# First attention on eight cores: scores of one head on both halves of the partitions, and weight casts spread over the pairs of heads

**Profiler page.** How to read it: one execution, slowest core, us unless ns; L and a number is a source line. 1 busy time by engine, 2 the same in 40 slices (tenths; PEclk the granted TensorE clock), 3 DMA queues, 4 the chain that set the end, 5 groups by cost and what they waited for, 6 DMA issues and landing times.

```text
span 2525.4 us, 29580 instructions; the slowest of 8 cores (2442.2 to 2525.4 us)
## 1 busy us (share of the span) xinstructions
PE 1643.0 (65%) x9067; PEld 717.5 (28%) x9067; DVE 1294.6 (51%) x1825; ACT 1174.0 (46%) x1773; POOL 246.5 (10%) x280
## 2 busy tenths in 40 slices
PE   0674766656666956688682777677789564878730
PEld 0231212111212333255451331111223331555420
DVE  1543467656767775133335745555666851323234
ACT  0564589968888701011110248787897410111100
POOL 1001000000000003211111200000000022111123
PEclk9896888978888977799895896788899776989875
DMA  6060459940000002289997431111110022699968
GB/s 175 0 192 8 70 60 109 109 67 9 9 1 1 1 34 104 90 294 321 320 297 221 150 68 42 42 38 38 67 63 5 34 92 100 215 324 333 321 214 275
DMA packets 84777, 310.31 MB, mean 123 GB/s; under 512 B 10512, under 2 KB 13072, under 8 KB 71634
## 3 DMA queue, kind: packets, MB, share of 16 engines
q0 software_dynamic: 37008, 181.85, 28.9%
q1 hardware_dynamic: 45314, 118.18, 13.6%
q10 hardware_dynamic: 2304, 8.39, 1.0%
HBM read 257.82 MB, written 104.40 MB: 143 GB/s over the span
## 4 chain that ended last, share of the span: by engine, by line
PE 44%; DMA 17%; issue 15%; DVE 11%; ACT 10%; another core or an unknown queue 1%; SPq 1%; ACTq 0%; POOL 0%; DVEq 0%; POOLq 0%
DMA arA<-xs 10%; PE psB L748 7%; PE psA L783 4%; PE psB L1033 4%; PE psA L869 3%; PE psB L883 3%; ACT arC L1225 3%; PE psB L842 3%; PE psA L944 2%; PE psA L1012 2%; PE psB L783 2%; DMA arD<-ys,posu 2%; PE psA L828 2%; DMA ys<-arA 2%; ACT arD L1151 2%
## 5 line engine op out<-in xcount | busy, mean ns | idle before, releaser
L1225 ACT ACTIVATE arC<-psA 128x1024 bf16<-128x1024 f32 (+1 forms) x320 | 272.7, 901 | 68.1 <-PE psA L1012 35.2
L1672 DVE TENSOR_TENSOR arD<-arC,arA 128x1024 bf16<-128x1024 bf16 (+1 forms) x320 | 189.4, 611 | 193.3 <-ACT arC L1225 149.2
L1180 ACT ACTIVATE arA<-psA,b1all 128x256 bf16<-128x256 f32 x184 | 76.7, 470 | 440.7 <-PE psA L869 440.4
L783 PE MATMUL psA<-arA 64*128 64x512 bf16 x684 | 178.2, 431 | 120.4 <-ACT arD L1151 120.4
L1568 DVE COPY arA<-psB 128x1024 f32<-128x1024 f32 x92 | 112.7, 1225 | 231.6 <-PE psB L883 223.1
L1151 ACT ACTIVATE arD<-psA 128x1024 bf16<-128x1024 f32 x171 | 175.0, 1023 | 101.9 <-PE psA L783 78.3
L1033 PE MATMUL psB<-arD,arC 128*128 128x512 bf16 (+3 forms) x640 | 205.1, 409 | 25.1 <-DVE arD L1672 24.9
L748 PE MATMUL psB<-xnT,arC 128*128 128x512 bf16 x768 | 191.4, 397 | 37.2 <-DMA arC<-w_inT_t 37.2
L1421 DVE TENSOR_REDUCE Sa<-xn_tok 128x1 f32<-128x1024 f32 x128 | 156.0, 1219 | 87.0 <-ACT xn_tok L1157 87.0
L1012 PE MATMUL psA<-arA,arC 64*128 64x512 bf16 (+3 forms) x640 | 129.7, 397 | 81.6 <-ACT arC L1225 76.5
L1421 DVE TENSOR_REDUCE Sa<-arC 128x1 f32<-128x1024 f32 x128 | 155.1, 1211 | 18.3 <-ACT arC L1157 18.3
(11 more groups left out here) (297 smaller groups left out, 2740.8 us busy)
## 6 DMA issues: line engine op xcount, KB each, us to landing
ys<-arA SPq DMA_DIRECT2D x92, 512.0 KB
arA<-xs SPq DMA_DIRECT2D x46, 512.0 KB
w_b<-W_t POOLq DMA_DIRECT2D x2, 8192.0 KB, 126.1
xs<-arC SPq DMA_DIRECT2D x1, 11776.0 KB, 38.4
stream<-x ACTq DMA_DIRECT2D x16, 512.0 KB, 15.3
arA<-tbl SPq DMA_DIRECT2D x8, 1024.0 KB, 5.6
out<-stream SPq DMA_DIRECT2D x16, 512.0 KB, 4.3
arC<-w_inT_t POOLq DMA_DIRECT2D x24, 256.0 KB, 7.8
```

The costliest lines, as they stand in the source:

```text
L783: mm = e.matmul(abank(2 * v + h)[:, ts(mc, 512)], qkb[hs, p % 2, 0, ts(qt)], qkb[hs, p % 2, 1, ts(2 * half + mc, 512)], start=True, stop=True)
L1225: e.activation(ering[:, r % 3, :, a:512], sbank(n)[:, :, a:512], AF.Exp, bias=-CSTAB, scale=0.125).then_inc(sm["b_exp"], 1)
L1672: e.tensor_tensor(pring[:, r % 4, :, a:512], ering[:, r % 3, :, a:512], ebv(g, x0, 512 - a), Alu.mult).then_inc(sm["b_mul"], 1)
```

**Starting point.**

| what | value |
|---|---|
| median time | 2504.76 us (2504.34 to 2554.9, 3 runs) |
| profiled execution's own time, its span | 2527.89 us, 2525.4 us |
| spans of the cores | 2442.2 to 2525.4 us |
| busy in the span | PE 65%, DVE 51%, ACT 46%, POOL 10% |
| first scores of the first attention to its last | 277.4 to 873.8 us |
| the two casts of 8192 KB each, issue to landing | 126.1 us (median) |

**Task.**

```python
x_proj = (layernorm(x) @ w_in.T + b_in).reshape(b, l, 16, 192)
q, k, v = jnp.split(x_proj, 3, axis=-1)
att = jnp.einsum('blhd,bmhd->blmh', q, k) * scale     # 2048 x 2048 scores a head
att = jax.nn.softmax(att, axis=2)
opt = jnp.einsum('blmh,blhd->blhd', att, v).reshape(b, l, d)
x = x + opt @ w_out.T + b_out
...
h = gelu(einsum('bsd,edh->bseh', x, W1) + b1); y = einsum('bseh,ehd->bsed', h, W2) + b2
```

**Modification.** Each pair's queries and the odd 512-column chunks of its keys are also copied by DMA to the opposite half of the partitions (`qswap`, `kswap`). A head's two score matmuls of a step then use the two halves, and each head's bank waits for its own release, three exponentials back. A projection is cut into four parts of two matmuls, one behind each head of two steps; an output projection into two parts of four. The first exponential of a step waits for the earlier one into the same scratch. The casts of the experts' weights are issued one expert (two DMAs of 1024 KB) a pair; those of the shared expert follow the last. The output projection's weights are loaded in three parts, since the copies use their place.

```diff
+    swp = [cb(arB, 0, [3072]), cb(arB, 3072, [3072]), cb(arC, 0, [3072])]
+    def qswap(p):
+        return swp[2 if p == 7 else p % 2][:, 0:2048]
+    def kswap(p):
+        return swp[2 if p == 7 else p % 2][:, 2048:3072]
...
-        if p < 7 and w >= 8 and w % 2 == 0:
-            return [("proj", p + 1, (w - 8) // 2)]
+        if p < 7 and w >= 9 and w % 2 == 1:
+            return [("proj", p + 1, (w - 9) // 2)]
...
+        for p in range(8):                        # SyncE's queue
+            e.wait_ge(sm["a_pj"], A_INDEX[("proj", p, 3)] + 1)
+            if p == 0:
+                e.wait_ge(sm["p_tbl"], 4)
+            if 2 <= p < 7:
+                e.wait_ge(sm["a_qk"], 64 * (p - 1))
+            for h in range(2):
+                e.dma_start(qswap(p)[other, :], qkb[own, p % 2, 0, :]
+                            ).then_inc(sm["d_swap"], 16)
+            e.wait_ge(sm["a_pj"], A_INDEX[("proj", p, 7)] + 1)
+            for h in range(2):
+                e.dma_start(kswap(p)[other, :]..., qkb[own, p % 2, 1, :]...
+                    ).then_inc(sm["d_swap"], 16)
...
+        def cast(p):                              # GpSimd's queue
+            e.wait_ge(sm["a_qk"], 64 * p + 2)
+            for d_, s_ in [(W1_b, W1t), (W2_b, W2t)]:
+                e.dma_start(d_[p], s_[p]).then_inc(sm["d_ffn_cast"], 16)
         for j in range(24):
+            if j >= 9 and j % 3 == 0:
+                cast(j // 3 - 3)
...
-                e.dma_start(woa, WoutT.rearrange("a p c -> p a c")
+                e.dma_start(woa[:, 6:8, :],
+                            WoutT[6:8].rearrange("a p c -> p a c")
-            if j == 11:
-                for d_, s_ in [(W1_b, W1t), (Ws1_b, Ws1t), (W2_b, W2t),
-                               (Ws2_b, Ws2t)]:
-                    e.dma_start(d_, s_).then_inc(sm["d_ffn_cast"], 16)
+        cast(5)
+        for p in (5, 6):
+            a = 18 - 3 * p
+            e.wait_ge(sm["a_qk"], 64 * (p + 1))
+            e.dma_start(woa[:, a:a + 3, :], ...)
+            cast(p + 1)
+        for d_, s_ in [(Ws1_b, Ws1t), (Ws2_b, Ws2t)]:
+            e.dma_start(d_, s_).then_inc(sm["d_ffn_cast"], 16)
...
         for v in range(256):                      # TensorE
             if v % 32 == 0:
                 e.wait_ge(sm["a_pj"], A_INDEX[("proj", p, 7)] + 1)
+                e.wait_ge(sm["d_swap"], 64 * (p + 1))
-            if v >= 1:
-                e.wait_ge(sm["a_exp"], 2 * v - 1)
-            for mc in range(2):
-                for h in range(2):
-                    hs = slice(64 * h, 64 * h + 64)
-                    mm = e.matmul(abank(2 * v + h)[:, ts(mc, 512)],
-                                  qkb[hs, p % 2, 0, ts(qt)],
-                                  qkb[hs, p % 2, 1, ts(2 * half + mc, 512)],
-                                  start=True, stop=True)
-                    if mc == 1:
-                        mm.then_inc(sm["a_qk"], 1)
-            for kind, p, i in a_jobs(v):
-                job(kind, p, i)
+            for h in range(2):
+                if 2 * v + h >= 3:
+                    e.wait_ge(sm["a_exp"], 2 * v + h - 2)
+                e.matmul(abank(2 * v + h)[:, 0:512],
+                         qkb[own, p % 2, 0, ts(qt)],
+                         qkb[own, p % 2, 1, ts(2 * half, 512)],
+                         start=True, stop=True)
+                e.matmul(abank(2 * v + h)[:, 512:1024],
+                         qswap(p)[other, ts(qt)],
+                         kswap(p)[other, ts(half, 512)],
+                         start=True, stop=True).then_inc(sm["a_qk"], 1)
+                if p < 7 and v % 32 >= 8:
+                    q = 2 * (v % 2) + h
+                    job("proj", p + 1, (v % 32 - 8) // 2, (2 * q, 2 * q + 2))
+                elif jobs and jobs[0][0] == "out":
+                    job(*jobs[0], (4 * h, 4 * h + 4))
+            if jobs and jobs[0][0] in ("ratio", "spread"):
+                job(*jobs[0])
...
             if h == 0:                            # ScalarE
+                if v >= 1:
+                    e.wait_ge(sm["a_exp"], 2 * v - 1)
                 e.activation(escr, abank(u), AF.Exp, ...)
```

More of the change, by code:

```diff
@@ L119, in build_nc @@
         "p_silu0", "p_silu1", "p_sq", "p_stat", "p_tbl", "p_texp", "p_zero",
-        "d_prow",
+        "d_prow", "d_swap",
     )}
@@ L487, in sync_prog @@
                     ).then_inc(sm["d_zero"], 16)
+        for p in range(8):
[5 more added lines that the diff above has]
+            for h in range(2):
+                own = slice(64 * h, 64 * h + 64)
+                other = slice(64 - 64 * h, 128 - 64 * h)
+                e.dma_start(qswap(p)[other, :], qkb[own, p % 2, 0, :]
+                            ).then_inc(sm["d_swap"], 16)
+            e.wait_ge(sm["a_pj"], A_INDEX[("proj", p, 7)] + 1)
+            for h in range(2):
+                own = slice(64 * h, 64 * h + 64)
+                other = slice(64 - 64 * h, 128 - 64 * h)
+                e.dma_start(kswap(p)[other, :].rearrange(
+                    "p (a c) -> p a c", a=2),
+                    qkb[own, p % 2, 1, :].rearrange(
+                        "p (a b c) -> p a b c", a=2, b=2)[:, :, 1, :]
+                    ).then_inc(sm["d_swap"], 16)
         sync_ffn(e, 0)
@@ L513, in sync_ffn @@
         e.wait_ge(sm["a_res" if f == 0 else "b_res"], 32 if f == 0 else 16)
-        e.wait_ge(sm["d_ffn_cast"], 64)
+        e.wait_ge(sm["d_ffn_cast"], 288)
         e.dma_start(ws1, Ws1_b).then_inc(sm["d_ws"], 16)
@@ L577, in gpsimd_attn_a @@
             if j == 5:
-                e.dma_start(woa, WoutT.rearrange("a p c -> p a c")
+                e.dma_start(woa[:, 6:8, :],
+                            WoutT[6:8].rearrange("a p c -> p a c")
                             ).then_inc(sm["d_aw"], 16)
-            if j == 11:
-                for d_, s_ in [(W1_b, W1t), (Ws1_b, Ws1t), (W2_b, W2t),
-                               (Ws2_b, Ws2t)]:
-                    e.dma_start(d_, s_).then_inc(sm["d_ffn_cast"], 16)
+        cast(5)
+        for p in (5, 6):
+            a = 18 - 3 * p
+            e.wait_ge(sm["a_qk"], 64 * (p + 1))
+            e.dma_start(woa[:, a:a + 3, :],
+                        WoutT[a:a + 3].rearrange("a p c -> p a c")
+                        ).then_inc(sm["d_aw"], 16)
+            cast(p + 1)
+        for d_, s_ in [(Ws1_b, Ws1t), (Ws2_b, Ws2t)]:
+            e.dma_start(d_, s_).then_inc(sm["d_ffn_cast"], 16)
     def gpsimd_ffn(e, f):
@@ L738, in tensor_attn_a, with job @@
     def tensor_attn_a(e):
-        def job(kind, p, i):
+        def job(kind, p, i, part=(0, 8)):
             k = A_INDEX[(kind, p, i)]
             ps = pjbank(k)
-            if k >= 2:
+            if k >= 2 and part[0] == 0:
                 e.wait_ge(sm["a_pj"], k - 1)
@@ L745, in job @@
                 j, lsub = 3 * p + i // 4, i % 4
-                e.wait_ge(sm["d_win"][j % 6], (j // 6 + 1) * 16)
-                for kk in range(8):
+                if part[0] == 0:
+                    e.wait_ge(sm["d_win"][j % 6], (j // 6 + 1) * 16)
+                for kk in range(*part):
                     mm = e.matmul(ps, wring[:, j % 6, kk, :],
@@ L761, in job @@
                 lt, dc = i // 2, i % 2
-                for pp in range(7):
+                for pp in range(part[0], min(part[1], 7)):
                     e.matmul(ps, vT[:, pp, ts(lt)], woa[:, pp, ts(dc, 512)],
                              start=(pp == 0), stop=False)
-                mm = e.matmul(ps, ones1[:], boutR[0:1, ts(dc, 512)],
-                              start=False, stop=True)
-            mm.then_inc(sm["a_pjm"], 1)
+                if part[1] == 8:
+                    mm = e.matmul(ps, ones1[:], boutR[0:1, ts(dc, 512)],
+                                  start=False, stop=True)
+            if part[1] == 8:
+                mm.then_inc(sm["a_pjm"], 1)
         e.wait_ge(sm["ln_copy"], 16)
@@ L772, in tensor_attn_a @@
             job(kind, p, i)
-        e.wait_ge(sm["d_aw"], 48)
+        e.wait_ge(sm["d_aw"], 32)
         for v in range(256):
@@ L777, in tensor_attn_a @@
                 e.wait_ge(sm["a_pj"], A_INDEX[("proj", p, 7)] + 1)
-            if v >= 1:
-                e.wait_ge(sm["a_exp"], 2 * v - 1)
-            for mc in range(2):
-                for h in range(2):
-                    hs = slice(64 * h, 64 * h + 64)
-                    mm = e.matmul(abank(2 * v + h)[:, ts(mc, 512)],
-                                  qkb[hs, p % 2, 0, ts(qt)],
-                                  qkb[hs, p % 2, 1, ts(2 * half + mc, 512)],
-                                  start=True, stop=True)
-                    if mc == 1:
-                        mm.then_inc(sm["a_qk"], 1)
-            for kind, p, i in a_jobs(v):
-                job(kind, p, i)
+                e.wait_ge(sm["d_swap"], 64 * (p + 1))
+            if v == 7 * 32 + 8:
+                e.wait_ge(sm["d_aw"], 80)
+            jobs = a_jobs(v)
+            for h in range(2):
+                if 2 * v + h >= 3:
```

(5 more changed lines are left out.)

**Estimate beforehand.** ScalarE was taken to pace the first attention, about 597 us of the span. Gains of 38 + 15 + 16 + 4 less costs of 6 gave 67 us off 2505: 2438 us, range 2415 to 2478.

**Effect.** The edit saved 2.8% of the run time.

| | before | changed |
|---|---|---|
| median time, us | 2509.34 (2504.34 to 2587.74, 5 runs) | 2436.12 (2423.75 to 2498.69, 5 runs) |
| profiled execution, us | 2527.89 | 2436.12 |
| ratio, 95% interval | | 0.9718 (0.9665 to 0.9772): 57 to 84 us faster |
| first scores of the attention to its last reciprocal, us | 277.4 to 878.4 | 274.0 to 788.3 |
| from there to the end of the span, us | 1647.0 | 1646.1 |

The last two lines are of the slowest core of each profile. There the attention is 86.7 us shorter, and what follows it takes the same time. Some executions of every kernel run with one die at a lower clock, some per cent longer; the ratio leaves them out.

The account below looks back on a forecast made before the run.

Parts of the forecast that it names:

- The pace: First attention: ScalarE goes from one first exponential to the next in 1.94 us where scores are there in time.
- Projections in pieces: First attention: pieces of two matmuls fit behind each bank, so 0.45 us lost in every second step goes, 38 us.
- Steps without projections: First attention, steps without projections: their small waits for scores go, some 15 us left in the table of waits.
- The stall behind the casts: First attention loop: projection weights queued behind the big casts stopped it for 16.7 us; with one expert per pair this goes.
- Pair 7, 4 us gained: Last pair of the first attention: TensorE is busy 69.45 of 79 us, so the split brings little, 4 us.
- Costs of 6 us: First pair's wait for copied keys, 0 to 5 us, and slow clock rise at pairs' first projections, some 3 us.
- The way to the slower side: First attention: TensorE, with projections in crumbs, is granted the low clock; about 2570 us; chance of slower 0.07.

**Why the prediction was right.**

The forecast was 2438 us and a gain of 67 us; measured were 2436 us and 57 to 84 us. The main cause is the one named: ScalarE, which paces the first attention, no longer waits for scores, but for a moment at each pair's first projections and in pair 7, the last. A pair of heads takes 61.7 us instead of 72.0, and the stall of 16.4 us is gone; in the profiles the attention is 86.7 us shorter.

- **The pace.** The forecast took 1.94 us a step (one tile of 128 queries against half of the keys, for both heads: two exponentials) as ScalarE's own pace. The mechanism is right; the pace itself was a little better, 1.90 us. Over the 224 steps of seven pairs that is some 10 us, which the forecast did not have. The kernel without the copies kept 1.94 to 1.95; why the pace fell is not shown.
- **Projections in pieces, 38 us.** Right in mechanism, low in size. Of a pair's 72.0 us the eight steps without projections took 18.9 (2.36 each) and the 24 others 53.1; the latter now take 46.5, so 6.6 us a pair, and 48 in seven (the first had 7.3). 0.45 us in every second step was read off a stretch at the high clock; the first projections of each pair run at the low clock and cost more. The gain cannot be put down to the pieces alone: with a projection cut in two in the old kernel a pair took 65.7 us, with the copies and the release bank by bank but whole projections 65.1, with both 61.7. Either one brings 6 to 7 of the 10.3 us.
- **Steps without projections, 15 us.** Too low: this term failed in size. It was taken as what was left in the table of waits, and that table understates: it counts a wait from the end of the record before (1.01 to 1.02 us long), but a step's first exponential can start 0.93 us after the start of the one before it (564.21 to 565.14 us in the kernel before), so that each wait costs about 0.09 us more than the table has. Most of these steps ran at the low clock, 2.36 us each, because scores waited for the exponential just ahead of them and then took 1.04 us in place of 0.61; they now take 1.90. Over seven pairs that is 23.5 us (130.0 to 106.5 for the 56 steps). Cutting projections does not touch it (the kernel without the copies kept 2.36 us there), releasing each bank on its own does (with whole projections these steps took 1.90).
- **The stall behind the casts, 16 us.** Right in the profile: 16.4 us, and with small casts alone in the old kernel pair 3 took 71.5 us. What the forecast missed is that this term is not a constant. The stall is a race between fixed casts and the loop; in the old kernel with faster projections it was 32 us, and in the changed kernel with the big casts put back 104.6 us, now for a key copy of 128 KB that took 117.2 us to land. Without the small casts the change would have been a small loss (2547 us against 2527 before).
- **Pair 7, 4 us gained.** Wrong in sign: 78.7 to 80.1 us. Its first eight steps gained 3 us, like those of other pairs. In the rest TensorE is the limit, as said, and the cut adds two changes a step between score matmuls on 64 rows and output matmuls on 128. A step went from 2.47 to 2.69 us, about 0.11 us a change; with the output projections uncut pair 7 took 75.6 us.
- **Costs of 6 us** (first copies up to 5 us, clock ramp 3 us). The sum was met, by other shares. The first copies cost nothing that shows: TensorE's weight load sat idle 0.42 us between the last projection and the first scores, as in the kernel before. The clock's rise cost twice what was allowed: at each pair's first projections, still at the low clock, ScalarE's step took 2.25 to 2.82 us in place of 1.90 (in pair 0 the next one 2.36 as well), 5.9 us in pairs 0 to 6.
- **The way to the slower side,** TensorE held at the low clock. It did not happen, but it is real: with the two matmuls of a bank one after the other on the same half, TensorE was busy 99.9% and stayed at the low clock, pairs took 108.4 us and the kernel 2771 us.

That the total came out within 2 us is in good part luck. In the profiles the steps gained some 24 us more than forecast (71 us with the clock's rise taken off, against 38 + 15 - 6), the stall 1 us more, and pair 7 5 us less, which makes the 86.7 us. The timed gain is some 15 us less than that. This last gap is not explained; what follows the attention took between 1632 and 1647 us in the eight profiles, and the kernel before had a median of 2506 us on one chip and 2527 on another, so differences of this size occur outside the part that was changed.

The Trainium skill, page "TensorE: Matmul & The Clock Gate", section "The mechanism" of its part on packing, says that matmuls on different groups of rows can run at the same time; the traces agree, the two score matmuls of a bank, on different halves, start at the same 562.48 us in the changed kernel, and 0.40 us apart where both were put on one half.

**What to carry to other kernels.**

When a paced engine shows small waits before each item, compare the spacing of its items, stretch by stretch and at each clock, with its best spacing: the table of waits alone understates it, here by 0.09 us a wait. Two remedies of one wait do not add up: the cut and the release bank by bank brought 6 to 7 us each alone and 10.3 together. Let each buffer be released on its own, and put side jobs between in pieces no longer than the slack; but not where the engine that runs them is itself the limit, since each change of matmul shape costs (here about 0.11 us). Before a loop is made faster, ask which fixed transfer it races: here a 16 us stall became 32 and then 105 us with nothing but a faster loop and small copies beside big casts.

**What the runs showed of the hardware.**

- A busy TensorE need not get the high clock: 99.9% busy for 92 us at 0.50, with half of its instructions on 64 rows and one at a time. With the same matmuls in pairs side by side the clock rose to 0.98 in each pair of heads. The Trainium skill, page "TensorE: Matmul & The Clock Gate", section "What's actually happening", has recent activity release the throttle; by busy time alone this run does not agree.
- A 128 KB copy between partitions took 117.2 us beside four large casting DMAs, and 2.4 to 4.3 us in the changed kernel, where the small casts had landed before it was issued.
- Casts that kept the DMA engines' share at 1.00 did not slow a loop whose operands were already there: a pair took 72.0 us with them and at a share of 0.07.
- A change between 64-row score matmuls and 128-row matmuls costs about 0.11 us, an estimate from a step of 2.47 us that became 2.69 with two more.
- The records of ScalarE's exponentials grew from 1.02 to a mean of 1.26 us while their starts stayed 0.95 us apart on average. In the changed kernel a record is 1.57 us just before the step in which ScalarE waits, and 1.02 right after it. So a longer record is not slower work here, and the spacing of starts is the pace; what fills the record is not shown.
